# Value product steps moved together in TensorE's order in a token transformer

## The edit

TensorE's list is sorted as before. Then, for every unit g and sequence b, step AVb.0 is taken out and put back directly ahead of AVb.1, and AVb.2 directly ahead of AVb.3. No other engine's list changes, and no instruction is added or dropped. In the order of before AVb.2 and AVb.3 are neighbours. Between AV0.0 and AV0.1 lie S0.4, C1, S0.5 and the transposes C5; between AV1.0 and AV1.1 lie the feed-forward matmuls C30 to C33, S1.4 to S1.7, steps of other units and the long C4. The order becomes: S1.7, AV1.0, AV1.1, AV1.2, AV1.3.

```diff
 def places_of(engine):
 
-    rows = [(STARTS[g] + at, step, g) for step, at in PLACES[engine] for g in range(LAYER_PAIRS)]
+    rows = sorted((STARTS[g] + at, step, g) for step, at in PLACES[engine] for g in range(LAYER_PAIRS))
+    if engine == "pe":
+        for first, second in ((0, 1), (2, 3)):
+            for b in range(2):
+                for g in range(LAYER_PAIRS):
+                    early = next(x for x in rows if x[1:] == ("AV%d.%d" % (b, first), g))
+                    rows.remove(early)
+                    rows.insert(next(i for i, x in enumerate(rows) if x[1:] == ("AV%d.%d" % (b, second), g)), early)
     last = LAYER_PAIRS - PAIRS
-    return [(step, g) for _, step, g in sorted(rows) if (g < last or step not in ("C5", "C5c")) and (g < PAIRS or step not in START_STEPS)
+    return [(step, g) for _, step, g in rows if (g < last or step not in ("C5", "C5c")) and (g < PAIRS or step not in START_STEPS)
             and (g >= 2 or step != "GA")]
```

## The computation

```python
for i in range(N):                                  # N = 4 layers
    q = (x @ Wq[i] + bq[i]).reshape(b, s, H, DK).transpose(0, 2, 1, 3)
    k = (x @ Wk[i] + bk[i]).reshape(b, s, H, DK).transpose(0, 2, 1, 3)
    v = (x @ Wv[i] + bv[i]).reshape(b, s, H, DK).transpose(0, 2, 1, 3)
    scores = jnp.einsum('bhqd,bhkd->bhqk', q, k) * scale
    attn = jax.nn.softmax(scores, axis=-1)
    o = jnp.einsum('bhqk,bhkd->bhqd', attn, v)      # the value products
    o = o.transpose(0, 2, 1, 3).reshape(b, s, D) @ Wo[i] + bo[i]
    x = _layernorm(x + o, g1[i], be1[i])
    f = jax.nn.relu(x @ W1[i] + b1[i]) @ W2[i] + b2[i]
    x = _layernorm(x + f, g2[i], be2[i])
```

## The kernel as it stood

| what | before |
|---|---|
| device time, median of 3 (lowest to highest) | 1120.76 us (1116.46 to 1120.85) |
| span of the profiled execution | 1115.5 us |
| its device time | not listed apart from the three; the lowest of them is 1116.46 us |
| TensorE matmuls busy, whole span | 980.4 us (88%) |
| VectorE, ScalarE, GpSimd busy | 606.8 us, 593.6 us, 425.6 us |
| TensorE busy from 110 to 410 us, in six stretches of 50 us | 49.37 to 50.00 us each |
| ScalarE busy in the same stretches | 33.64 to 34.43 us each |
| granted TensorE clock in the same stretches | 1.00 |
| value product matmuls | 1024, from 57.6 to 459.1 us |

### One profiled run, no edit

How to read it: one execution, slowest core, us unless ns; L and a number is a source line. 1 busy time by engine, 2 the same in 40 slices (tenths; PEclk the granted TensorE clock), 3 DMA queues, 4 the chain that set the end, 5 groups by cost and what they waited for, 6 DMA issues and landing times. The chain is left out here.

```text
span 1115.5 us, 21061 instructions
## 1 busy us (share of the span) xinstructions
PE 980.4 (88%) x7350; PEld 707.9 (63%) x7350; DVE 606.8 (54%) x1802; ACT 593.6 (53%) x1332; POOL 425.6 (38%) x620
## 2 busy tenths in 40 slices
PE   2499999999999998635896999996899999997898
PEld 1256666666666665323685667775688888885564
DVE  4366766666667664126354111116277777784773
ACT  4166676676666665316534543325455555543476
POOL 6326777776667666548003000014400000037200
PEclk9689999999999999866698899998799999996899
DMA  4755444645564440010100011010000010006841
GB/s 131 166 106 131 94 93 100 149 111 108 108 143 94 93 96 9 1 33 0 46 3 9 20 30 38 19 34 1 20 11 11 11 54 15 1 1 146 205 96 37
DMA packets 54416, 71.82 MB, mean 64 GB/s; under 512 B 9476, under 2 KB 46624, under 8 KB 50464
## 3 DMA queue, kind: packets, MB, share of 16 engines
q1 hardware_dynamic: 53160, 67.33, 26.0%
q0 software_dynamic: 1152, 3.15, 1.2%
HBM read 48.96 MB, written 17.56 MB: 60 GB/s over the span
## 5 line engine op out<-in xcount | busy, mean ns | idle before, releaser
L2231 DVE TENSOR_REDUCE t_nmax<-banks 128x2 f32<-128x512 f32 x256 | 166.6, 685 | 90.9 <-PE banks L2041 83.7
L2160 ACT ACTIVATE t_probs<-banks 128x512 f32<-128x512 f32 x256 | 144.9, 592 | 80.1 <-PE banks L2063 79.0
L2041 PE MATMUL banks<-t_packed 96*128 96x256 bf16 x512 | 91.3, 279 | 15.3 <-DMA t_packed<-t_qk_pairs 12.8
L2319 POOL TENSOR_SCALAR xhat<-t_rbuf,mv,rstd 128x128 f32<-128x128 f32 x128 | 100.1, 795 | 3.4
L2063 PE MATMUL banks<-t_packed 120*128 120x256 bf16 x512 | 92.6, 278 | 9.1 <-DMA t_packed<-t_mT 8.6
L2041 PEld LDWEIGHTS banks<-t_packed 96*128 96x128 bf16 x512 | 46.7, 99 | 57.7 <-issue 27.2
L858 ACT ACTIVATE hid<-banks,b 128x512 f32<-128x512 f32 x64 | 43.5, 686 | 69.0 <-PE banks L763 68.3
L2063 PEld LDWEIGHTS banks<-t_packed 120*128 120x128 bf16 x512 | 46.4, 99 | 48.2 <-issue 21.2
L1192 ACT ACTIVATE l_probs<-banks,l_shift 128x256 f32<-128x256 f32 x128 | 59.4, 472 | 28.2 <-DVE l_shift L1233 25.5
L2076 PE MATMUL banks<-t_probs,t_v 128*32 128x256 f32 x1024 | 72.9, 389 | 0.5 <-ACT t_probs L2160 0.5
L901 DVE SCALAR_TENSOR_TENSOR acc<-banks,gates,acc 128x128 f32<-128x128 f32 (+1 forms) x72 | 20.1, 342 | 97.8 <-PE banks L783 97.8
(11 more groups left out here) (374 smaller groups left out, 2091.1 us busy)
## 6 DMA issues: line engine op xcount, KB each, us to landing
t_qk_pairs<-t_parts SPq DMA_DIRECT2D x32, 384.0 KB, 2.5
t_packed<-t_qk_pairs SPq DMA_DIRECT2D x32, 384.0 KB, 5.3
t_packed<-t_qk_pairs SPq DMA_DIRECT2D x32, 256.0 KB, 5.9
t_packed<-t_qk_pairs SPq DMA_DIRECT2D x32, 128.0 KB, 6.7
w<-in_L_ffn_w SPq DMA_DIRECT2D x16, 256.0 KB, 2.7
t_packed<-t_mT SPq DMA_DIRECT2D x32, 96.0 KB
g_qk_pairs<-g_parts SPq DMA_DIRECT2D x8, 384.0 KB, 5.1
g_packed<-g_qk_pairs SPq DMA_DIRECT2D x8, 384.0 KB, 5.0
```

Source lines behind the costliest of these rows:

```text
L2041: ins = pe.matmul(m.mbank[:, n % 3, i * S:(i + 1) * S], m.packed[0:MROW, 0, p, h, c + qt * P:c + (qt + 1) * P], m.packed[0:MROW, 1, p, h, ...
L2160: act.activation(m.probs[:, n % 6, :], m.sbank[:, n % 2, :], ACT.Exp).then_inc(sem["probs_ready"], 1)
L2231: dve.tensor_reduce(m.nmax[:, b, u // 4, 2 * hp:2 * hp + 2], m.mbank[:, n % 3, :].rearrange("p (i k) -> p i k", i=2), AX.X, ALU.max, negat ...
L2319: ins = pool.tensor_scalar(m.xhat[:, k, i, :], m.rbuf[:, k, i, :], m.mv[:, k, i, 0:1], m.rstd[:, k, i:i + 1], ALU.subtract, ALU.mult)
```

## Timing with the edit

New time over old: 1.0053, so slower.

The changed kernel takes 1124.11 us (median of 7 runs, 1121.73 to 1127.46) where the kernel before, run beside it, takes 1118.24 us (median of 7, 1115.84 to 1120.85). The ratio is 1.0053, with a 95% interval from 1.0039 to 1.0066: slower by half a per cent, near 6 us. The spans of the profiled executions are 1123.1 and 1115.5 us.

A forecast was written before the change was run, and what follows sets the result against it. TensorE, busy 49.37 to 50.00 of every 50 us, was taken to bound the token layers. Saved overhead -7.4, stall +9.8 and C30's wait +3.2 gave +5.6 us on 1120.8: 1126 us, range 1117 to 1134 us.

The forecast's parts named there:

- The main cause: TensorE ahead of AV1.3: E1.6 and E1.7 must wait for AV1.0's buffers, a stall of 0.6 us per unit, 9.8 us in all.
- the saved overhead: Value steps on TensorE: each move ends one lone group, saving 0.23 us; 0.46 us per unit, 7.4 us for 16 units.
- the wait of C30: Ahead of C30, which needs x1T: 0.1 to 0.3 us of AV1.0's removal is lost, 1.6 to 4.8 us over 16 units.
- that of C1: Behind AV0.0's old place, C1 waits for ScalarE's copy in the same way; given no size, left to the range.
- the number of units: Token layers: the per-unit saving and losses were counted over 16 units.
- The way to the other side: E1.6 starts earlier or later TensorE gaps absorb the stall, leaving mainly saved overhead: about 1115 us; faster by over 0.5%: 0.12.

## Afterwards

### Why the prediction came out right, and where its terms were off

The kernel was forecast at 1126 us in a range of 1117 to 1134 us, most likely slower; it took 1124.11 us, 5.9 us more than the 1118.24 us of the kernel before in the same series. The forecast was 5.6 us more, added to 1120.8 us, the median of the first three runs of the kernel before.

**The main cause held.** The value step AV1.0 (heads 0 to 3 of the second sequence, first half of the keys) reads two of six exponential buffers. Moved beside AV1.1 it comes only behind the long block C4 and the score step S1.7. The exponentials E1.6 and E1.7 that write into its buffers then have to wait for it: before, E1.6 ran under C4 and E1.7 0.10 us after the start of the AV1 group, and now both come behind AV1.0. AV1.3 needs both, so TensorE waits. With AV1.0 moved alone the kernel took 1124.81 us, as slow as with the whole change; with the whole change and eight buffers, the order of TensorE untouched, it took 1117.14 us, 0.9986 of before (0.996 to 1.0011); eight buffers on the order of before changed nothing (1117.42 us, 0.9997 of before). The forecast put AV1.3 at 1.9 us after AV1.0, and it starts 283.89 - 281.99 = 1.90 us after it. From the start of the group to the next step it is 284.46 - 281.99 = 2.47 us, where it was 1.43: 1.04 us more, for a step that itself takes 0.43, so the stall is 0.6 us per unit, as forecast. The Trainium skill, Perfetto Trace Analysis, section Optimization Strategy, reads a gap that repeats on the busiest engine as possibly too few buffers; the trace agrees, with 13 equal gaps of 0.40 us between 110 and 440 us, and the eight buffers removed them.

**The term that failed is the saved overhead.** The forecast counted 0.23 us per move, 0.46 us per unit and 7.4 us in all. The overhead itself is real: a lone step occupied 0.66 us, one inside a group 0.43 us, and the group of four took 1.93 us where three took 1.50. The Trainium skill, TensorEngine Tiling (Array Packing), section Key Properties, says that a change of tiling mode drains TensorE; the trace agrees as far as that each lone group costs 0.23 us beyond its work, and no run separates a drain from other costs of a lone group. But none of it reached the unit. With the stall removed by eight buffers, the unit took 25.44 us against 25.41. Taking AV1.0 away ahead of C30, the first feed-forward matmul, shortened the way from AV0.2 to C30 by 4.86 - 4.44 = 0.42 us and not by 0.66, since C30 then waits for ScalarE's copy x1T, and joining AV1.0 to the group cost 1.93 - 1.50 = 0.43 us. With AV0.0 moved alone it is the same: taken away ahead of C1, the output projection, it shortened the way from the AV1 group to C1 by 5.41 - 4.99 = 0.42 us, as C1 then waits for ScalarE's copy t_oT, and beside AV0.1 it lengthened the way from there to AV0.2 by 4.68 - 4.25 = 0.43 us. The forecast had the wait of C30 as 0.1 to 0.3 us (measured: 0.66 - 0.42 = 0.24) and left that of C1 to the range. With 0.24 us for each of the two waits the sum would have been -0.46 + 0.61 + 0.24 + 0.24 = +0.63 us per unit, near what the steady unit shows: 26.00 - 25.41 = 0.59 us.

**Behind the copy stands a second bound that the forecast did not have.** The transposes C5 need xhat, which comes from C4 over VectorE and GpSimd. They start right behind it: 10.51 us after C4 in the kernel before, 10.53 us with AV0.0 moved alone and 10.54 us with the whole change and eight buffers. With AV0.0 moved alone C1 came 0.42 us earlier and C5 no earlier. So where there is no stall, nothing that is saved between C4 and C5 shortens the unit. With the whole change and six buffers the stall makes TensorE later than xhat (C5 starts 263.24 - 252.10 = 11.14 us after C4), and there the wait for the copy counts.

**The second term that was off is the number of units.** The forecast multiplied a steady unit by 16. By the steady unit, the 15 stretches from the first C4 to the last would have cost 15 x 0.59 = 8.9 us; the traces show (485.57 - 95.62) - (479.64 - 96.07) = 6.4 us. In the traced execution of the kernel before, TensorE waited 0.63, 0.73 and 0.63 us for DMAs at 102.4, 110.1 and 212.2 us, and at those places the changed kernel had no such wait: 2.0 of the 2.5 us. That is no rule: with AV1.0 moved alone the trace has three such waits (0.31, 0.63 and 0.36 us), and the same stretch is 7.4 us longer than before, where 15 x 0.48 = 7.2 us were to be expected. The spans of the profiled executions differ by 7.6 us; 1.7 us of that come behind the last C4, in stages that the change does not touch, while the seven times of the kernel before lie up to 5.0 us apart. So a saving counted too high and a loss counted too often nearly cancelled, and the sum of +5.6 us came closer to the measured +5.9 us than its terms deserved: that closeness is luck.

**The way to the other side did not come.** The forecast named an earlier start of E1.6, or the stall being made good in later gaps, with 1115 us. Neither was found in the steady stretch; E1.6 started 0.76 us after AV1.0 (282.75 - 281.99), and a lone value step takes 0.64 us.

**What moving AV0.0 does alone was only half understood.** Alone it lengthened the steady unit by 0.44 us to 25.85 us: ahead of C5, which xhat holds at 10.5 us after C4, AV0.0 had been nearly free, and beside AV0.1 it costs its whole 0.43 us. Beside the move of AV1.0 this cost shrinks to 26.00 - 25.89 = 0.11 us, because the stall there already gives xhat its time. The kernel with AV0.0 moved alone took 1120.06 us, 1.0022 of before (0.9999 to 1.0044), so its device time does not settle whether this move costs anything.

### What to carry to other kernels

Before a step is moved later in an engine's order, ask which buffers it frees and when their next writer could have run: here a step worth 0.43 us held back two exponentials, one of which had been hidden under a 3.7 us matmul block, and the engine that was the bottleneck then waited for them. Overhead saved on a busy engine counts only where the next step is ready earlier: look at how soon the operands of the following steps come, not only that of the next one. Here two copies of ScalarE came 0.2 us too late, and behind them a chain over VectorE and GpSimd held the transposes at 10.5 us after C4. A steady unit times the number of units is only an estimate of the whole: it gave 8.9 us where 6.4 were measured with the whole change, and 7.2 us where 7.4 were measured with AV1.0 moved alone.

### What the runs showed of the hardware that was not expected

TensorE's granted clock near the end of the token layers differed between the traces. Ahead of that stretch TensorE was busy for only about 2 of 5 us in all of them (1.99 us before, from 440 to 445 us; 2.30 us after and 2.22 us with AV0.0 alone, both from 445 to 450 us). Then the granted clock was 0.50 for 5 us before and with the whole change, but 1.00 with AV0.0 moved alone. The same four records of C30 and C31, before and with AV0.0 alone:

```profile
448.00 3.23 PE L2117 MATMUL banks<-x1T,wff 128*128 128x512 f32 x4
```

```profile
450.74 1.98 PE L2124 MATMUL banks<-x1T,wff 128*128 128x512 f32 x4
```

They took 3.78 us with the whole change and 2.56 us with the change and eight buffers. This is one traced execution of each kernel; whether the clock falls in the same way in every execution was not tried, so it is not shown that the order of the steps decides it. Between the kernel before and the one with AV0.0 moved alone it is worth 3.23 - 1.98 = 1.25 us on these records and 2.57 us from C5 to the score step behind them. In these two traces it offsets more than a third of the steady loss, which is 15 x 0.44 = 6.6 us.
